# A graph network's first edge layer: the bias addition of the edge values on GpSimd, and a new order of VectorE's work

## What was changed

On GpSimd the loop over the gathers of the first layer is replaced by one that follows the chunks as the other engines do: the gathers of chunk c+1 are issued in blocks of eight, and between the blocks GpSimd adds the bias to the blocks of chunk c that ScalarE has scaled. VectorE no longer adds the bias and waits for GpSimd's addition instead. On VectorE some operations change place: the load of the first nodes into registers is split in two and put behind the leaky ReLU, two one-hot comparisons move into the softmax, the spreads of block 1 move ahead of the copy of the softmax weights, the reciprocal of block 0 goes behind the weighted one-hots, and the scores of block 2 alternate with the last eight tile additions. The other two edge layers keep their code.

```diff
+            def gather_block(c, q, s):
+                for j in range(s * SB, s * SB + SB):
+                    pool.indirect_dma_start(g(q, j, ZW), None, src_tab[0],
+                                            bass.IndirectOffsetOnAxis(idx[:, q, j:j + 1], 0)).then_inc(gather_in[q][s], 16)
+            def indices(c, q):
+                pool.wait_ge(expanded, TC * c + (EXP_CREDIT - TC))
+                pool.tensor_copy(idx[:, q, :], src_i[:, bass.ds(TC * c, TC)]).then_inc(idx_ready, 1)
+                pool.wait_ge(idx_ready, c + 1)
...
+            def add_bias(c, q, s):
+                zz = ze2[:, q, s * SB:s * SB + SB, 0:D]
+                pool.wait_ge(scaled, TC * c + (s * SB + SB))
+                pool.tensor_tensor(zz, zz, be.unsqueeze(1).to_broadcast([P, SB, D]), ALU.add).then_inc(biased, 1)
...
+                    if finish:
+                        add_bias(prev, pq, 3)
+                    if onward:
+                        indices(c + 1, pq)
+                        gather_block(c + 1, pq, 0)
+                        gather_block(c + 1, pq, 1)
+                    if compute:
+                        add_bias(c, q, 0)
+                    if onward:
+                        gather_block(c + 1, pq, 2)
+                    if compute:
+                        add_bias(c, q, 1)
+                    if onward:
+                        gather_block(c + 1, pq, 3)
+                    if compute:
+                        add_bias(c, q, 2)
...
-            gathers(0)
+            indices(0, 0)
+            for s in range(NSB):
+                gather_block(0, 0, s)
+            skewed_chunks(pool, edges0)
...
-                ordered(v.transpose(blk[:, 2, :], cq[:, 0:32]))
+                step(v.transpose(blk[:, 2, :], cq[:, 0:32]))
+                if between is not None:
+                    between(0)
+                ordered()
...
-                ordered(v.transpose(blk[:, 6, :], blk[:, 5, :]))
+                step(v.transpose(blk[:, 6, :], blk[:, 5, :]))
+                if between is not None:
+                    between(1)
+                ordered()
...
-                dve.wait_ge(scaled, TC * c + (s * SB + SB))
-                ordered(v.tensor_tensor(zz, zz, be.unsqueeze(1).to_broadcast([P, SB, D]), ALU.add))
-                ordered(v.scalar_tensor_tensor(zz, zz, 0.01, zz, ALU.mult, ALU.max))
+                dve.wait_ge(biased, NSB * c + (s + 1))
+                step(v.scalar_tensor_tensor(zz, zz, 0.01, zz, ALU.mult, ALU.max))
+                if meanwhile is not None:
+                    meanwhile()
+                ordered()
...
+            def first_nodes(c, half):
+                lo = half * (TC // 2)
+                dve.load(firsts[lo:lo + TC // 2], first_i[0:1, bass.ds(TC * c + lo, TC // 2)])
...
-                        edge_values(prev, pq, NSB - 1)
+                        edge_values(prev, pq, NSB - 1, lambda: first_nodes(prev, 0))
...
-                        dve.load(firsts, first_i[0:1, bass.ds(TC * prev, TC)])
-                        softmax(prev, prev, pq, lt0_ps)
-                    if compute:
-                        spreads(c, q, 0)
+                        softmax(prev, prev, pq, lt0_ps, (lambda k: turned_onehots(c, 5 + k)) if compute else None)
+                    elif compute:
                         turned_onehots(c, 5)
                         turned_onehots(c, 6)
+                    if compute:
+                        spreads(c, q, 0)
+                        spreads(c, q, 1)
                     if finish:
                         dve.wait_ge(weights_turned, prev + 1)
                         v.tensor_copy(ex[:, :], ex0_ps).then_inc(ex_ready, 1)
-                    if compute:
-                        inverse_root(c, 0)
                     if finish:
                         dve.wait_ge(ex_ready, prev + 1)
                         for j in range(SB):
                             weighted_onehot(prev, j)
+                    if compute:
+                        inverse_root(c, 0)
...
-                        edge_values(c, q, 0)
-                        spreads(c, q, 1)
+                        edge_values(c, q, 0, (lambda: first_nodes(prev, 1)) if finish else None)
...
-                        edge_values(c, q, 2)
+                        leaky_values(c, q, 2)
                     if onward:
                         turned_onehots(c + 1, 0)
                         turned_onehots(c + 1, 1)
...
+                    for m in range(SB):
+                        if compute:
+                            score(q, 2, m)
+                        if finish:
+                            sum_tiles(prev, 24 + m, 25 + m)
+                        if compute and m == 3:
+                            spreads(c, q, 3)
+                            ordered()
+                        if compute and m == 6:
+                            inverse_root(c, 3)
```

More of the change, by code:

```diff
@@ L66 @@
                 "newt": 2048, "tab": 2304, "h1": 2824, "h2": 3336, "small": 3848}
-STEPS = {"edges0": 86, "edges1": 36, "edges2": 32, "nodes0": 0, "nodes1": 24, "nodes2": 18, "nodes3": 18}
+STEPS = {"edges0": 126, "edges1": 36, "edges2": 32, "nodes0": 0, "nodes1": 24, "nodes2": 18, "nodes3": 18}
 def graph_kernel(nc, t, out):
@@ L196, in graph_kernel @@
         scaled = sem("scaled")
+        biased = sem("biased")
         gather_in = [[sem(f"gather_in{q}{k}") for k in range(NSB)] for q in range(2)]
@@ L549, in gathers @@
             def gathers(k):
-                width = ZW if k == 0 else KW
                 def body(i):
@@ L554, in body @@
                         gc = 2 * i + (q + CH * k)
[L556 to L559, removed]
+                        pool.wait_ge(acc_done, gc * TC + (ACC_CREDIT - TC))
                         pool.sem_inc(host, 1)
@@ L564, in body @@
                         for j in range(TC):
-                            pool.indirect_dma_start(g(q, j, width), None, src_tab[k],
+                            pool.indirect_dma_start(g(q, j), None, src_tab[k],
                                                     bass.IndirectOffsetOnAxis(idx[:, q, j:j + 1], 0)
@@ L569, in gathers, with edges0, step @@
                     body(i)
+            def gather_block(c, q, s):
[6 more added lines that the diff above has]
+                pool.wait_ge(idx_ready, c + 1)
+                pool.sem_inc(host, 1)
+            def add_bias(c, q, s):
+                zz = ze2[:, q, s * SB:s * SB + SB, 0:D]
+                pool.wait_ge(scaled, TC * c + (s * SB + SB))
+                pool.tensor_tensor(zz, zz, be.unsqueeze(1).to_broadcast([P, SB, D]), ALU.add).then_inc(biased, 1)
+            def edges0(compute, finish, onward):
+                def step(c, ih, q):
+                    prev, pq = c - 1, 1 - q
+                    if finish:
[14 more added lines that the diff above has]
+                        add_bias(c, q, 2)
+                return step
             def clear_acc(n):
@@ L1309, in nodes0, with softmax @@
                                   nb("small", p, 2).unsqueeze(2).to_broadcast([P, GK, 2])).then_inc(tab_copied, 1)
-            def softmax(gc, c, q, lt):
+            def softmax(gc, c, q, lt, between=None):
                 pf = pen_f[:, bass.ds(c, 1), :].rearrange("p a e -> p (a e)")
@@ L1413, in inverse_root, with leaky_values, score, edge_values @@
                 v.reciprocal(att[:, 4, s * SB:s * SB + SB], att[:, 3, s * SB:s * SB + SB]).then_inc(rstd_ready, 1)
-            def edge_values(c, q, s):
+            def leaky_values(c, q, s, meanwhile=None):
                 zz = ze2[:, q, s * SB:s * SB + SB, 0:D]
-                dve.wait_ge(scaled, TC * c + (s * SB + SB))
-                ordered(v.tensor_tensor(zz, zz, be.unsqueeze(1).to_broadcast([P, SB, D]), ALU.add))
-                ordered(v.scalar_tensor_tensor(zz, zz, 0.01, zz, ALU.mult, ALU.max))
+                dve.wait_ge(biased, NSB * c + (s + 1))
[3 more added lines that the diff above has]
+                ordered()
+            def score(q, s, m):
+                j = s * SB + m
+                step(v.tensor_tensor_reduce(out=dots[:, m % 4, :], in0=ze2[:, q, j, 0:D], in1=ae,
+                                            scale=1.0, scalar=0.0, op0=ALU.mult, op1=ALU.add,
+                                            accum_out=att[:, 7, j:j + 1]))
+            def edge_values(c, q, s, meanwhile=None):
+                leaky_values(c, q, s, meanwhile)
                 for m in range(SB):
[L1422 to L1425, removed]
+                    score(q, s, m)
                     if m % 4 == 3:
-                        ordered(ins)
+                        ordered()
+            def first_nodes(c, half):
+                lo = half * (TC // 2)
+                dve.load(firsts[lo:lo + TC // 2], first_i[0:1, bass.ds(TC * c + lo, TC // 2)])
             def weighted_onehot(c, j):
@@ L1458, in run @@
                     if finish:
-                        dve.load(firsts, first_i[0:1, bass.ds(TC * prev, TC)])
```

(26 more changed lines are left out.)

## The program it belongs to

```python
x = jnp.concatenate([nfeat[src], efeat, nfeat[dst]], axis=1)
x = _inst_norm(x)
e = _leaky_relu(x @ W_e.T + b_e)
attn = e @ a_e
m = jax.ops.segment_max(attn, dst, num_segments=N_NODES)
ex = jnp.exp(attn - m[dst])
denom = jax.ops.segment_sum(ex, dst, num_segments=N_NODES)
alpha = ex / denom[dst]
attn_feat = jax.ops.segment_sum(alpha[:, None] * e, dst, num_segments=N_NODES)
```

## The kernel as it stood

| what | before |
|---|---|
| median of three runs | 5047.02 us (5041.55 to 5057.87) |
| profiled execution, its own time | 5050.19 us |
| its span | 5048.4 us |
| VectorE busy, 300 to 1600 us | 1018.78 us |
| TensorE busy, 300 to 1600 us | 1003.35 us |
| ScalarE busy, 300 to 1600 us | 688.82 us |
| GpSimd busy, 300 to 1600 us | 692.25 us |

### One profiled run, no edit

One profiled execution on the slowest core, in us unless ns is written; L12 is line 12 of the kernel. 1 busy time (PEld: TensorE's weight loads), 2 busy tenths in 40 slices (PEclk: granted clock), 3 DMA queues, 4 the chain that ended last, 5 costly groups with the idle time before them and its releaser, 6 DMA issues.

```text
span 5048.4 us, 103937 instructions
## 1 busy us (share of the span) xinstructions
PE 3284.1 (65%) x22923; PEld 3048.8 (60%) x22923; DVE 3350.7 (66%) x11037; ACT 1916.6 (38%) x6292; POOL 2542.5 (50%) x2594
## 2 busy tenths in 40 slices
PE   4677777777777744446666666665546666666642
PEld 2577777777777733346666666644436666666631
DVE  4377777877777864446666666655536666666667
ACT  1455555555555511123343434321113333333323
POOL 1575555555555200067777777700047777777710
PEclk6698888998888965557777777777767777777765
DMA  4554444444444301133333333300012222222211
GB/s 109 148 135 121 121 121 118 120 118 119 122 122 120 88 17 30 32 64 79 79 79 78 78 78 78 73 16 26 25 38 55 54 54 54 54 54 54 54 30 34
DMA packets 776654, 384.93 MB, mean 76 GB/s; under 512 B 430072, under 2 KB 722912, under 8 KB 776218
## 3 DMA queue, kind: packets, MB, share of 16 engines
q1 hardware_dynamic: 696410, 213.62, 18.4%
q0 software_dynamic: 79872, 168.00, 13.4%
HBM read 356.64 MB, written 27.80 MB: 76 GB/s over the span
## 4 chain that ended last, share of the span: by engine, by line
PE 28%; DVE 19%; POOL 17%; issue 15%; ACT 6%; DMA 6%; DVEq 3%; SPq 1%; ACTq 0%; POOLq 0%
POOL gall L565 17%; PE bank L928 5%; PE bank L929 4%; PE zb L905 2%; DMA gall<-x_pad 2%; DMA efr<-in_edge_attr_dram 2%; DVE dots L1423 2%; PE zb L963 2%; DVE ze L1420 2%; PE zb L964 2%; ACT ze L658 2%; DVE ze L1419 2%; PE zb L965 2%; DVE acc L1444 2%; PE bank L974 2%
## 5 line engine op out<-in xcount | busy, mean ns | idle before, releaser
L565 POOL DMA_INDIRECT gall<-src_tab,idx x2496 | 2463.6, 987 | 801.0 <-issue 729.4
L928 PE MATMUL bank<-s_oh,gall 128*128 128x128 f32 x3328 | 746.7, 310 | 192.9 <-ACT ze L722 191.4
L1376 DVE TENSOR_TENSOR acc<-acc,bank 128x256 f32 x1664 | 701.4, 422 | 31.7 <-PE bank L929 14.3
L929 PE MATMUL bank<-s_oh,ze 128*128 128x128 f32 x3328 | 702.2, 296 | 0.0
L928 PEld LDWEIGHTS bank<-s_oh,gall 128*128 128x128 f32 x3328 | 566.3, 213 | 216.6 <-issue 193.2
L1344 DVE TENSOR_SCALAR s_oh<-iota_row,rel 128x128 f32<-128x128 f32 x1664 | 489.8, 298 | 270.5 <-PE bank L929 216.1
L929 PEld LDWEIGHTS bank<-s_oh,ze 128*128 128x128 f32 x3328 | 565.6, 213 | 0.0
L625 ACT ACTIVATE oht<-bank 128x512 f32<-128x512 f32 x416 | 247.5, 595 | 775.0 <-PE zb L905 569.4
L974 PE MATMUL bank<-s_oh,ze 128*128 128x128 f32 x1664 | 369.2, 307 | 248.6 <-DVE acc L1444 183.7
L572 POOL MEMSET acc<- 128x13312 f32 x3 | 33.6, 11191 | 940.0 <-PE bank L1052 461.7
L887 PE MATMUL bank<-ident,s_oh 128*128 128x128 f32 x1664 | 448.8, 286 | 11.4 <-DVE s_oh L1344 9.5
(11 more groups left out here) (253 smaller groups left out, 6131.0 us busy)
## 6 DMA issues: line engine op xcount, KB each, us to landing
win<-dst_tab SPq DMA_DIRECT2D x832, 65.0 KB
efr<-in_edge_attr_dram SPq DMA_DIRECT2D x104, 384.0 KB
gall<-src_tab,idx POOLq DMA_INDIRECT x2496
s_oh<-rel_d SPq DMA_DIRECT2D x104, 256.0 KB
win<-dst_tab SPq DMA_DIRECT2D x1664, 2.0 KB
efr<-in_edge_attr_dram SPq DMA_DIRECT2D x104, 192.0 KB
gall<-x_pad SPq DMA_DIRECT2D x104, 128.0 KB, 2.2
efr<-in_edge_attr_dram SPq DMA_DIRECT2D x103, 128.0 KB
```

The costliest lines, as they stand in the source:

```text
L565: pool.indirect_dma_start(g(q, j, width), None, src_tab[k], bass.IndirectOffsetOnAxis(idx[:, q, j:j + 1], 0)).then_inc(gather_in[q][j // S ...
L928: mm(slot[:, 0:P], vals(j), s_oh[:, j, :], start=True, stop=True)
L929: mm(slot[:, P:2 * P], dens(j), s_oh[:, j, :], start=True, stop=True).then_inc(agg_done, 1)
L1376: v.tensor_tensor(win_acc, win_acc, agg_ps(j % AGG_RING).rearrange("p (a n) -> p a n", a=2), ALU.add).then_inc(acc_done, 1)
```

## A guess before measuring

GpSimd's in-order queue was taken to bound the first edge layer: 41.6 + 1.8 + 10.4 + 10 = 63.8 us a chunk, 1.9 more, 25 times, plus 47 us. Forecast 5090 us, between 4985 and 5175.

## Measured

Slower: a run takes 0.67% more time than it did.

The changed kernel took 5081.91 us (median of five runs, 5075.98 to 5088.43), the kernel before 5049.57 us over five runs (5041.55 to 5057.87): a ratio of 1.0067, with a 95% interval of 1.0047 to 1.0087. It is 32 us slower. The profiled execution has a span of 5080.1 us.

A forecast was written before the change was run, and what follows sets the result against it.

The forecast's parts named there:

- GpSimd's queue as the period: First edge layer: each chunk runs on GpSimd's one in-order queue, period 63.8 us, 1.9 more than before, 25 times, plus 47 us.
- the wait for block 3: GpSimd waits for block 3's scaling, about 10 us a chunk from VectorE's release, and cannot overlap it with gathers queued behind.
- 32 gathers with their issue: GpSimd's gathers in the first edge layer, busy and issue time, 41.6 us a chunk.
- index copy and hand-over: GpSimd's index copy with its hand-over in the first edge layer, 1.8 us a chunk.
- four additions: Bias additions on GpSimd, 2.6 us each, taken from 2.0 to 3.3 by the memset's rate; four are 10.4 us a chunk.
- The price of the addition: GpSimd's addition of 1024 elements, at two to three memset passes with start cost 2.0 to 3.3 us; 2.6 taken.
- VectorE's savings become waits: VectorE's saved time turns into waits for the biased blocks, since each addition on GpSimd stands behind eight or sixteen gathers.
- Four additions (4.9 us) and two waits (3.4 us) off VectorE: Additions removed, register load (1.9 us) and root wait (1.5 us) mostly hidden: alone about 8 us of 61.9, 200 over 25 periods.

## Review

### Why the forecast was right, and where its reasoning was not

The forecast was slower, 5090 us, 43 above the time before; measured were 5082 us, 32 more. The direction and the size came out, but the place of the loss was wrong: the forecast put 47 us into a longer period, and the loss came from the filling of the pipeline, which was not in its sum. That the two sizes lie so near is luck.

**The main cause.** The loss is the filling of the pipeline. GpSimd works in order, and in the first step the additions for chunk 0 stand behind the gathers of chunk 1. Block 0 of chunk 0 is scaled by 204.5 us, but its addition starts at 226.7 us, when 16 gathers of chunk 1 have been issued, and VectorE waits 27.8 us for it. The first scores are complete at 267.7 us where they were at 234.5. Of these 33 us the slightly shorter periods give 6 back, and 4 more are lost behind the layer's last softmax; why, no run shows. With only chunks 0 and 1 biased on VectorE the first scores came at 234.1 us, and the kernel took 5054 us, against 5051 for the kernel before beside it.

**The step that failed: GpSimd's queue as the period, 63.8 us, 1.9 more than before, 25 times.** The forecast added up GpSimd's queue, gathers, index copy, additions and the wait for block 3, and took the sum for the period. The period is 61.7 us, 0.2 less than before, and nothing was allowed for the fill, which was the loss (33 us at the first copy of the scores). Two terms were too large:

| term a chunk, us | forecast | measured |
|---|---|---|
| 32 gathers with their issue | 41.6 | 41.1 (677.3 + 186.6 over 21) |
| index copy and hand-over | 1.8 | 1.0 (4.5 + 17.1 over 21) |
| four additions | 10.4 | 8.8 (2.195 each) |
| wait from the third addition's end to the fourth's start | 10 | 9.9 |
| other waits for ScalarE | 0 | 0.8 ((225.0 - 21 times 9.9) over 21) |

The sum is 61.6 us. That it meets the period shows little by itself: an engine's work and waits fill the period whatever sets its length, and with half of the gathers left out the waits grew by 19 us where some 20 us of gathers had been. Here is GpSimd's ring as the changed kernel's timeline has it, additions and index copy without the gathers between:

```profile
807.76 2.20 POOL L581 TENSOR_TENSOR ze<-ze,rows 128x1024 f32<-128x1024 f32 x1
819.88 2.19 POOL L581 TENSOR_TENSOR ze<-ze,rows 128x1024 f32<-128x1024 f32 x1 [9.92 <-ACT ze L695]
822.00 0.22 POOL L574 CAST idx<-src_i 128x32 int32 x1
...
843.62 2.18 POOL L581 TENSOR_TENSOR ze<-ze,rows 128x1024 f32<-128x1024 f32 x1 [0.57 <-ACT ze L695]
...
856.99 2.19 POOL L581 TENSOR_TENSOR ze<-ze,rows 128x1024 f32<-128x1024 f32 x1 [0.45 <-ACT ze L695]
...
870.07 2.20 POOL L581 TENSOR_TENSOR ze<-ze,rows 128x1024 f32<-128x1024 f32 x1
882.20 2.18 POOL L581 TENSOR_TENSOR ze<-ze,rows 128x1024 f32<-128x1024 f32 x1 [9.93 <-ACT ze L695]
```

From 819.88 to 882.20 us one turn takes 62.3 us. The wait of 9.9 us before the fourth addition is there in both turns, and the sum from durations had it right: leaky ReLU, two one-hot comparisons, seven scores with tile additions, the reciprocal and the scalings.

The price of the addition had no row. The Trainium skill, GPSIMD Engine Reference, section 3.1, has 4497 ns for a float32 addition of 2048 elements; half of that is an estimate of 2.25 us for 1024, and the trace agrees, with 2.195 us.

**VectorE's savings become waits, since each addition stands behind gathers: half right.** VectorE does wait, 9.5 us a chunk for GpSimd's additions. In the first turn the reason given is the right one: there the additions stand behind 16, 8 and 8 gathers, and that is the fill. From then on the gathers are hardly what VectorE waits for. With half of the gathers left out of the layer the period fell by only 1.1 us, VectorE still waited 181.6 us for the additions between 300 and 1600 us, where it had waited 199.3, and GpSimd stood waiting for ScalarE instead. What sets the period is rather a ring through three engines that is closed four times a chunk: the reciprocal on VectorE, the scaling on ScalarE, the addition on GpSimd, the leaky ReLU and the scores on VectorE. Two runs speak for it, that with half of the gathers and that with additions of one tile in eight, where a shorter addition alone took 4.5 us off the period; its hops were not measured one by one. GpSimd's own queue is almost exactly as long, so that the trace alone could not tell the two apart: in the turn shown GpSimd waits 0.57 and 0.45 us for ScalarE before the first two additions, and not at all before the third.

**Four additions (4.9 us) and two waits (3.4 us) off VectorE alone would save about 8 us of 61.9: 3.0 of it came.** The new order of VectorE alone, with the bias still on VectorE, saved 3.0 us a chunk and 1.7% of the whole time (0.9825), near the 3.4 us of the two waits that it hides. This is in part chance: it also took away a wait of 2.2 us for the softmax weights and brought one of 4.1 us for ScalarE's squares, and neither was in the forecast. Moving the bias alone, without the new order, lengthened the period by 3.3 us and cost 2.2% (1.0216). In the changed kernel the one pays for the other in the steady state, and the fill is what is left. So the 4.9 us of additions taken off VectorE were no gain here: VectorE waits 9.5 us a chunk for the blocks instead. Even with additions of an eighth of their size on GpSimd the period was 57.2 us, only 1.7 less than with the whole addition on VectorE in the same order.

**Why the moved addition costs 3 us a chunk.** By the account of the ring it lies on it and is longer there, 2.2 us beside 1.2, four times a chunk: 3.9 us by the durations. Shortened to 0.47 us, with the same waits, the additions brought the period down by 4.5 us, to 57.2. A part of this may be a stall of VectorE. Its timeline in the changed kernel, beside the addition that begins at 843.62 us and ends at 845.80:

```profile
843.28 0.34 DVE L1489 TENSOR_SCALAR s_oh<-iota_row,rel,ex 128x128 f32<-128x128 f32 x1
843.54 0.41 DVE L1502 TENSOR_TENSOR acc<-acc,bank 128x256 f32 x1
843.87 2.02 DVE L1489 TENSOR_SCALAR s_oh<-iota_row,rel,ex 128x128 f32<-128x128 f32 x1
845.80 0.41 DVE L1502 TENSOR_TENSOR acc<-acc,bank 128x256 f32 x1
```

The weighted one-hot (L1489) that starts at 843.87 us takes 2.02 us, where its neighbours take 0.34, and ends at 845.89, just behind the addition. Each of the 21 first additions of a chunk between 300 and 1600 us goes with one such instruction, 1.5 to 2.7 us longer than its neighbours and 1.8 on average; 14 of them start up to 0.5 us behind the addition's start and 7 up to 0.7 us ahead of it, by the records. The groups of these one-hots, 300 to 1600 us, in the kernel before, the changed one and that with additions of one tile in eight:

```profile
L1431 DVE TENSOR_SCALAR s_oh<-iota_row,rel,ex 128x128 f32<-128x128 f32 x672 | 222.2, 354 | 2.0
```

```profile
L1489 DVE TENSOR_SCALAR s_oh<-iota_row,rel,ex 128x128 f32<-128x128 f32 x672 | 261.3, 413 | 3.8 <-DVE ex L1526 3.8
```

```profile
L1489 DVE TENSOR_SCALAR s_oh<-iota_row,rel,ex 128x128 f32<-128x128 f32 x723 | 238.9, 354 | 4.2 <-DVE ex L1526 4.2
```

The mean rose from 354 ns to 413, 1.9 us a chunk, and is back at 354 with the short additions. The Trainium skill, SBUF — State Buffer, section "Who interferes with whom", says that VectorE in its two-port modes, which tensor_scalar can enter, and GpSimd use one pair of ports, and that one of them "fully blocks" until the other is through. The trace agrees as far as VectorE is concerned: the held one-hots end 0.1 us behind the addition. That these ran in such a mode is not shown, nor why the 7 that start ahead of the addition by the records are held all the same. Of the 4.5 us that the short additions gave back up to 1.9 can be the stall, an estimate from these means that holds if all of VectorE's lost time lies on the ring. How much of the 3 us is the stall and how much the length itself no run takes apart; for that GpSimd would have to make additions that nobody waits for.

### What to carry to other kernels

Work moved from the busiest engine to an idle one need not gain anything where it stays on a chain of latencies: compare its duration there with the one here, and add the stop at the other engine's queue. Engine time and waits that add up to the period do not show what sets it; take a term away and see whether the period follows. Read the first turn of a pipeline apart from its period: an in-order engine that runs ahead in the steady state runs ahead in the first turn too, and then its new duty starts behind the work of the next turn. When a change has two parts, run each alone; here a gain of 82 us stood hidden behind a loss of 116 us.

### What the runs showed of the hardware

In the changed kernel 21 of VectorE's tensor_scalar instructions (128 x 128 float32), which start from 0.7 us ahead of the start of an addition on GpSimd to 0.5 us behind it, take 1.9 to 3.0 us in place of 0.34 and end within 0.1 us of the addition's end. An addition of 128 x 1024 float32 on GpSimd takes 2.2 us, and one of 128 x 128 takes 0.47 us.
